# Attention-value products turned around: exponentials loaded as weights, 74 value columns streamed

**Profiler page.** The page is one execution under the profiler, slowest core; times in us unless marked ns, Lnnn a source line. Parts: engine busy times, 40 slices in busy tenths (PEclk is TensorE's granted clock), DMA queues, the critical chain, the costliest instruction groups (busy, mean ns, idle before and its releaser), DMA issues.

```text
span 2168.1 us, 29587 instructions
## 1 busy us (share of the span) xinstructions
PE 2072.3 (96%) x11688; PEld 1721.8 (79%) x11688; DVE 1114.6 (51%) x1951; ACT 1030.6 (48%) x1330; POOL 464.8 (21%) x445
## 2 busy tenths in 40 slices
PE   7899999999999999999986999999999999999998
PEld 4656787787877878778754898989888888989887
DVE  4666777777777777877795232221221312222212
ACT  4465766767667676676676223231322213232311
POOL 3232333233332333323344110101010010101010
PEclk9999999999999999999997999999999999999999
DMA  8453343333443334324522302010010202020100
GB/s 267 131 166 113 107 132 127 110 123 104 131 128 108 121 107 131 128 90 124 204 87 78 131 1 77 1 57 21 11 66 1 77 1 77 1 77 1 55 1 22
DMA packets 106442, 189.55 MB, mean 87 GB/s; under 512 B 23000, under 2 KB 23000, under 8 KB 105792
## 3 DMA queue, kind: packets, MB, share of 16 engines
q1 hardware_dynamic: 102064, 173.77, 25.3%
q0 software_dynamic: 2080, 6.79, 1.1%
q10 hardware_dynamic: 2160, 7.10, 1.0%
HBM read 130.39 MB, written 56.70 MB: 86 GB/s over the span
## 4 chain that ended last, share of the span: by engine, by line
PE 78%; DVE 7%; issue 4%; DMA 4%; ACT 3%; POOL 2%; SPq 1%; ACTq 0%; POOLq 0%; DVEq 0%
PE mm L1482 30%; PE pv L1802 9%; PE pv L1650 7%; PE sct L1805 6%; PE scs L1805 6%; PE mm L1512 4%; PE mm L1544 4%; PE scs L1554 4%; PE sct L1700 3%; DMA ks<-qk_scr 2%; DVE rowneg L1163 2%; DVE e_lo L1320 1%; PE mm L469 1%; PE pv L1660 1%; SPq L508 1%
## 5 line engine op out<-in xcount | busy, mean ns | idle before, releaser
L1163 DVE TENSOR_REDUCE rowneg<-scs 128x1 f32<-128x512 f32 x512 | 346.6, 682 | 221.5 <-PE scs L1554 221.2
L1406 DVE TENSOR_TENSOR h_lo<-g_f,h_hi 128x512 fp32r<-128x512 f32 x144 | 104.5, 726 | 690.3 <-ACT h_hi L1104 690.3
L1101 ACT ACTIVATE g_f<-mm,b_sb 128x512 f32<-128x512 f32 x144 | 99.1, 688 | 671.4 <-PE mm L1482 671.4
L1037 ACT ACTIVATE e_f<-sct 128x1024 f32<-128x1024 f32 x256 | 260.4, 1017 | 125.1 <-PE sct L1700 122.2
L825 POOL TENSOR_TENSOR e_lo<-e_f,e_hi 128x512 fp32r<-128x512 f32 x128 | 169.2, 1322 | 677.4 <-ACT e_hi L1045 677.3
L1482 PE MATMUL mm<-z_hi,w_hi 128*128 128x512 f32 x720 | 285.3, 396 | 2.5 <-DVE z_lo L1313 2.0
L1482 PE MATMUL mm<-z_lo,w_hi 128*128 128x512 f32 x720 | 284.3, 395 | 0.0
L1802 PE MATMUL pv<-w_piece,h_hi 128*128 128x256 f32 x1024 | 278.9, 281 | 0.3 <-DVE h_lo L1406 0.3
L1045 ACT ACTIVATE e_hi<-e_f 128x1024 fp32r<-128x1024 f32 x256 | 270.9, 1058 | 7.1
L1320 DVE TENSOR_TENSOR e_lo<-e_f,e_hi 128x1024 fp32r<-128x1024 f32 (+1 forms) x256 | 257.8, 1007 | 9.3 <-ACT e_hi L1045 9.3
L1554 PE MATMUL scs<-ks,qs 108*128 108x512 f32 x512 | 221.7, 436 | 16.9 <-DVE rowneg L1163 11.8
(11 more groups left out here) (192 smaller groups left out, 4246.6 us busy)
## 6 DMA issues: line engine op xcount, KB each, us to landing
qk_scr<-dense SPq DMA_DIRECT2D x72, 512.0 KB, 3.1
qs<-qk_scr SPq DMA_DIRECT2D x192, 144.0 KB
ks<-qk_scr SPq DMA_DIRECT2D x192, 144.0 KB
xt<-in_x SPq DMA_DIRECT2D x32, 288.0 KB, 4.1
xn<-x SPq DMA_DIRECT2D x32, 288.0 KB, 6.6
xr<-x SPq DMA_DIRECT2D x32, 288.0 KB, 5.8
out_x<-xr SPq DMA_DIRECT2D x32, 288.0 KB, 2.1
res<-in_x SPq DMA_DIRECT2D x28, 288.0 KB, 6.5
```

Source lines behind the costliest of these rows:

```text
L1037: act.activation(e_f[:, unit % 2, :].rearrange("p (k t) -> p k t", k=2), sct[:, :, :], ACT.Exp, scale=SCALE).then_inc(sct_free, 1)
L1163: dve.tensor_reduce(rowneg[:, t, q * HQ + i:q * HQ + i + 1], scs[:, tile % 2, :], AX_X, ALU.max, negate=True).then_inc(scs_free, 1)
L1406: dve.tensor_tensor(h_lo[:, j % 2, :], g_f[:, j % 2, :], f32(h_hi[:, j % 2, :]), ALU.subtract).then_inc(s["h_done"], 1)
```

**Starting point.**

| | before |
|---|---|
| time, median of 3 runs | 2172.34 us |
| profiled execution: time / span | 2169.91 / 2168.1 us |
| TensorE products, busy | 2072.3 us (96%), 11688 instructions |
| TensorE weight loads, busy | 1721.8 us (79%) |
| VectorE / ScalarE / GpSimd busy | 1114.6 / 1030.6 / 464.8 us |
| granted TensorE clock, mean | 0.989 of full speed |
| products with the values, `e_hi` / `e_lo` | 512 x 398 ns / 512 x 401 ns |
| turns of head sums | 512 x 229 ns busy, overlapping |
| copies of head sums on ScalarE | 128 x 588 ns |

**Task.**

```python
mods = (silu(c) @ ada_w + ada_b)[:, None, :]
m0, m1, m2, m3, m4, m5 = split(mods, 6)
y = layer_norm(x) * (1 + m1) + m0
qkv = y @ qkv_w + qkv_b                      # 576 -> 3 * 576
scores = einsum('bhqd,bhkd->bhqk', q, k) / sqrt(36)
attn = softmax(scores, axis=-1)              # 512 x 512 for each of 8 x 16 heads
out = einsum('bhqk,bhkd->bhqd', attn, v)
x = x + m2 * (out @ out_w + out_b)
y = layer_norm(x) * (1 + m4) + m3
x = x + m5 * (gelu(y @ w1 + b1) @ w2 + b2)   # 576 -> 2304 -> 576
```

**Change tried.** For each unit and tile of 256 keys the exponentials become the stationary operand (128 keys x 128 queries at a time) and the 74 columns of `v_sb` stream past. The result comes out as queries x 74, so the ScalarE copy and the TensorE turns of head sums go away. One unit has 16 products (2 halves x 2 key tiles x 4 query tiles) in place of 4. The loads of `w1` go from ScalarE's queue to GpSimd's, some output jobs (`Y`, `X`, `XT`) go to other units, layer norms move by a few units, the last two heads are normalised on VectorE, and an output product waits for its last turned chunk only ahead of its tail.

```diff
-S_UNITS = (5, 6, 10, 12, 14, 15, 18, 20, 22, 26)
+S_UNITS = (5, 8, 10, 12, 14, 15, 18, 20, 22, 26)
...
-    turns, chunks, values = (4, 5, 7, 8, 9), ...
+    turns, chunks, values = (4, 5, 6, 7, 9), ...
...
-        put(12, "XT", 1)
-        for n, unit in enumerate((6, 7, 9, 10, 14, 15, 18, 20)):
+        put(13, "XT", 1)
+        for n, unit in enumerate((7, 8, 10, 12, 14, 15, 18, 20)):
             put(unit, "Y", n // 2, n % 2)
-        for t, unit in enumerate((3, 8, 10, 15)):
+        for t, unit in enumerate((3, 8, 12, 15)):
             put(unit, "X", t)
...
-        def head_out(b, h):
-            act.wait_ge(pv_done, b * UN + 2 * h + 4)
-            if not (isinstance(b, int) and b == 0 and h < 2):
-                act.wait_ge(o_full, b * H + h - 1)
-            act.activation(pv_f[:, h % 2, :], pv[h % 2][0:VW, :], ACT.Copy).then_inc(pvf_done, 1)
...
         def norm(b, h):
-            dve.wait_ge(o_full, b * H + h + 1)
+            dve.wait_ge(pv_done, b * UN + 2 * h + 4)
...
-                    last = pe.matmul(pv[h % 2][0:VW, :], v_sb[:, 2 * pair + kk, h, :],
-                                     e[:, unit % 2, kk * T:(kk + 1) * T],
-                                     start=(pair == 0 and kk == 0 and part == 0),
-                                     stop=(pair == 1 and kk == 1 and part == 1))
+                    for t in range(NT):
+                        at = kk * T + t * P
+                        last = pe.matmul(pv[h % 2][:, MW * t:MW * t + VW], e[:, unit % 2, at:at + P],
+                                         v_sb[:, 2 * pair + kk, h, :],
+                                         start=(pair == 0 and kk == 0 and part == 0 and t == 0),
+                                         stop=(pair == 1 and kk == 1 and part == 1), skip_group_check=True)
             last.then_inc(pv_done, 1)
-        def merge_head(b, h):
-            pe.wait_ge(pvf_done, b * H + h + 1)
-            for t in range(NT):
-                last = pe.transpose(pv[h % 2][:, MW * t:MW * t + VW], pv_f[:, h % 2, t * P:(t + 1) * P],
-                                    ident[0:VW, 0:VW])
-            last.then_inc(o_full, 1)
```

More of the change, by code:

```diff
@@ L89, in put @@
         jobs[unit].append(job)
-    turns, chunks, values = (4, 5, 7, 8, 9), (11, 13, 16, 19, 23, 25, 27, 29), (17, 21, 24, 28)
+    turns, chunks, values = (4, 5, 6, 7, 9), (11, 13, 16, 19, 23, 25, 27, 29), (17, 21, 24, 28)
     if kind == "first":
@@ L184 @@
 PIECE_CHUNKS = (1, 5, 9, 13)
-LN_NEXT = {18: (0,), 22: (1,), 25: (2,), 26: (3,)}, {29: (0,), 30: (1, 2), 31: (3,)}
+LN_NEXT = {18: (0,), 22: (1,), 25: (2,), 26: (3,)}, {28: (0,), 30: (1,)}
+LN_LATE = {0: (2,), 2: (3,)}
 class Uses:
@@ L270, in conditioned_block @@
     res_end = lay.at
-    pv_f = lay.tile("pv_f", [VW, 2, T])
+    lay.at += 2 * T * 4
     o_sum = lay.tile("o_sum", [P, NO, NT, HD])
@@ L428, in conditioned_block @@
     pv_done = sem("pv_done")
-    pvf_done = sem("pvf_done")
     attn_done = sem("attn_done")
-    o_full = sem("o_full")
     rden_done = sem("rden_done")
@@ L637, in body @@
             if kind == "last":
+                neg_rows(b, 3)
                 store_res(b - 1, 3)
@@ L640, in body @@
                 load_m2(b)
-                neg_rows(b, 3)
                 sp.wait_ge(sct_full, b * UN + 24 + 1)
@@ L789, in normalise_head, with load_w1, load_w1_tail @@
                                rden[:, h % NO, :, :].to_broadcast([P, NT, HD]), ALU.mult).then_inc(attn_done, 1)
+        def load_w1(k):
+            pool.dma_start(raw_w1[:, k, :], w1[k * P:(k + 1) * P, :]).then_inc(w1_in[k], 16)
+        def load_w1_tail(half):
+            cols = slice(half * E // 2, (half + 1) * E // 2)
+            pool.dma_start(raw_tail[0:TAIL, :], w1[4 * P:D, cols]).then_inc(tail_in[half], 16)
+            pool.dma_start(raw_tail[TAIL:P, :], w1[4 * P:D, cols]).then_inc(tail_in[half], 16)
         def scale_bias(b):
@@ L859, in body @@
                 if kind == "last":
-                    if unit == 22:
+                    if unit == 4:
+                        for i in range(2):
+                            pool.wait_ge(dense_out[i], slot_writes(b, NC - 1 - i) + 16)
+                        pool.wait_ge(mm_full, uses.full(("V", 0, 1, NT - 1)))
+                        load_w1_tail(0)
+                    if unit in (5, 6, 8, 12):
+                        load_w1((5, 6, 8, 12).index(unit))
+                    if unit == 10:
+                        pool.wait_ge(sems_b["w_lo"], 1)
+                        pool.wait_ge(sems_b["w_hi"], 1)
+                        load_w1_tail(1)
+                    if unit == 24:
                         scale_bias(b)
-                    if 23 <= unit < 23 + NT:
-                        t = unit - 23
+                    if 25 <= unit < 25 + NT:
+                        t = unit - 25
                         if t == 0:
@@ L867, in body @@
             if kind == "last":
-                normalise_head(b, H - 2)
-                normalise_head(b, H - 1)
                 for t in range(NT):
@@ L998, in modulate_b @@
             act.activation(z_hi[:, k, :], g_f[:, k % 2, :], ACT.Copy).then_inc(sems_b["zhi_done"], 1)
[L1000 to L1006, removed]
         def piece_high(n):
@@ L1054, in body @@
                         turned_high(job, uses)
[L1055 to L1068, removed]
                 if kind == "last" and unit in PIECE_UNITS:
@@ L1072, in body @@
                 return
-            head_out(b, H - 1)
             for k in range(NK):
@@ L1354, in body @@
                 maximum(tiles[:1])
+                if kind == "mid":
+                    for t in LN_LATE.get(unit, ()):
+                        normalise(b + 1, xt, rstd_done, xhat_done, t)
                 if kind != "last" and ln:
@@ L1370, in body, with scale_head @@
                 return
+            def scale_head(h):
+                dve.wait_ge(attn_done, b * H + H - 2)
+                dve.wait_ge(rden_done, b * H + h + 1)
+                dve.wait_ge(o_done, b * H + h + 1)
+                dve.tensor_tensor(attn[:, :, h * HD:(h + 1) * HD], o_sum[:, h % NO, :, :],
+                                  rden[:, h % NO, :, :].to_broadcast([P, NT, HD]), ALU.mult).then_inc(attn_done, 1)
             low_half(b * UN + UN - 1, 1)
             norm(b, H - 2)
+            scale_head(H - 2)
             for k in range(NK):
@@ L1375, in body @@
             norm(b, H - 1)
+            scale_head(H - 1)
             def transposed_low(t):
@@ L1384, in body @@
             transposed_low(1)
-            piece_low(N_W1)
             for t in range(NT):
@@ L1390, in body @@
                     transposed_low(t + 2)
+            piece_low(N_W1)
         body(0, "first")
@@ L1532, in turn_attn, with output @@
             last.then_inc(mm_full, 1)
-        def output(job, uses, hi, lo, hi_tail, lo_tail):
+        def output(job, uses, hi, lo, hi_tail, lo_tail, tail=None):
             half = job[2]
@@ L1545, in output @@
                     n += 1
+            if tail is not None:
+                pe.wait_ge(xl_done, tail)
             pe.matmul(acc, hi_tail, wo_hi[:, 4, cols], start=False, stop=False)
@@ L1705, in body @@
                     some_scores(TILES[kind][unit - 1][2:])
[L1706 to L1709, removed]
                 some_scores(tiles[:1])
@@ L1728, in body @@
                         t = job[1]
-                        last_x = max(X_ORDER.index(("X", t)), X_ORDER.index(("XT", t // 2)))
-                        pe.wait_ge(xl_done, (b - 1) * len(X_ORDER) + last_x + 1)
-                        output(job, uses, ax_hi, ax_lo, axt_hi[:, t % 2, :], axt_lo[:, t % 2, :])
+                        turned = [(b - 1) * len(X_ORDER) + X_ORDER.index(x) + 1 for x in (("X", t), ("XT", t // 2))]
+                        pe.wait_ge(xl_done, turned[0])
+                        output(job, uses, ax_hi, ax_lo, axt_hi[:, t % 2, :], axt_lo[:, t % 2, :], max(turned))
                 for job in JOBS[kind].get(unit + 1, ()):
@@ L1742, in body @@
             product(b, UN - 1)
-            merge_head(b, H - 2)
             pe.wait_ge(yb_done, b * 2 * NT + 1)
@@ L1746, in body @@
                 transpose_b(0, k)
-            merge_head(b, H - 1)
             def transpose_attn(t):
```

**Effect.** Run time went up by 6.2%.

The changed kernel takes 2307.09 us (median of 4 runs, 2303.63 to 2307.79) beside 2170.86 us before (4 runs): ratio 1.0625, 95% interval 1.0606 to 1.0643. That is slower by 136 us; 2330 was predicted.

The account below looks back on a forecast made before the run. TensorE was taken to bound attention: +218 us for products, -28 for turns, -11 for score products behind them, about -25 of waits, sum +154 us; predicted 2330 us, range 2285 to 2440.

Parts of the forecast that it names:

- Price of a load, read from gaps: Attention's value products on TensorE: loads bound them at 0.112 us each, 1.79 us per unit, 459 us in all, 218 us more.
- The way to the other side: Value products: consecutive loads overlap, one per 0.055 us; products cost 225 us, kernel about 2120 us; faster overall given 0.12.
- load and stream add up: Value products: load and stream do not overlap, 0.14 us each, some 115 us more; no chance of its own given.
- Turns and the products behind them: TensorE in attention: 128 groups of four turns vanish, 28 us; score products behind them find their load hidden, 11 us.
- ScalarE's copies: ScalarE in attention: the change removes these copies, which are off the path, so they add nothing to the sum.
- Waits given back: TensorE's waits between 90 and 1200 us, about 57 us: about 25 vanish, for low halves (13.3 us) and some maxima.
- Moved jobs: Output jobs and weight loads put in other places: worth a few us at most.

**Why the prediction was right.**

The prediction said slower, at 2330 us; it became 2307 us. The main cause is the load of the exponentials as weights: with 128 float32r columns to load for each short product, one product follows another only every 0.107 us, and its stream of 74 columns carries no price beside that. Sixteen products of a unit take 1.71 us from start to start and replace four that took 0.94 us. Three measurements show it. With 64 columns loaded instead of 128 for the low halves, and the same streams, eight products fell from 0.90 to 0.47 us and the kernel to 2214.3 us. With 128 or 38 columns streamed past the same loads, eight products took 0.84 and 0.86 us. And with the old products, copies and turns put back into the new schedule the kernel took 2167.0 us, so the moved jobs are not the cause.

**Price of a load, read from gaps: right, with two errors that cancel.** The prediction took 0.10 to 0.11 us from places where nothing hid a load: after an idle stretch, a score product lasted 0.50 us and not 0.40, and the next came 0.33 us later instead of 0.235. It estimated 0.112 us per product, 1.79 us per unit. Measured: 0.107 us and 1.71 us, so this term was 20 us too large over the 256 units. What it left out is the load of the long product behind the short ones: the two score products there take 0.54 us instead of 0.47, some 18 us over 256 units. The prediction read such a load behind the turns, but put it at nothing behind the new products. That the two errors cancel was luck. The Trainium skill, page "TensorE: Matmul & The Clock Gate", section "LDWEIGHTS (loading the stationary operand)", gives a load's time as its columns over 1.2, in ns. Worked out from that, as an estimate, 128 columns take 107 ns and 64 take 53 ns; from product to product the traces have 0.107 us, which agrees, and 0.059 us, which is 6 ns more. The same page of the Trainium skill, section "Back-to-back issue gap", states about 81 ns per product of 128 columns in a sustained stream of loads and products; for float32r and 128 loaded columns the trace differs, with 0.105 us.

**The way to the other side: did not happen.** It was that consecutive loads of float32r columns overlap as the turns do, one per 0.055 us, which would have given 2120 us. A turn also loads 128 columns, but of plain float32, over 74 partitions and in transpose mode; its pace doesn't carry over, and which of the three makes the difference was not tried. Nor did load and stream add up, at 0.14 us each, which would have given some 115 us more: products that stream 128 columns instead of 74 still follow each other every 0.105 us.

**Turns and the products behind them: of the right size.** The turns cost 0.22 us per head, 28 us in all, and the load that showed in the score product behind each was put at 11 us. The turns are gone, and the mean of that score product fell from 436 to 415 ns, which is 11 us over 512 of them; an estimated 1 us of it belongs to idle stretches that vanished. ScalarE's copies, 75 us of busy time, were said to be off the path; no run removes them alone, but the sum below closes to some 10 us without them.

**Waits given back: mis-sized by 20 us.** The prediction counted 57 us of TensorE's waits between 90 and 1200 us (the trace has it idle for 62 us there) and let 25 us of them vanish. Until the last product with values TensorE was idle for 73.3 us before and for 28.6 us after, so 45 us vanished: 22 us of it up to the end of the seventh image and 22 us in the last. In the last image no projections fill the units; there TensorE idled 27.8 of 130.8 us, 10.4 us of it for the low halves from VectorE, 5.5 us for a DMA and 3.1 us for GpSimd's quarter of the low halves. The added work of TensorE filled those gaps, which is why this image grew by less than the others (+11 us against +18).

**The clock: not in the sum.** In the last image the granted clock fell from 0.93 to 0.82. As an estimate that is 0.18 x 143.4 = 26 us at 0.82, against 0.07 x 130.8 = 9 us before, so some 17 us of the loss. For the sum of the changes: TensorE's busy time up to the last product with values rose by 182.7 us, idle time fell by 44.7 us, together +138 us. The terms of the prediction make +179 us of busy time (218 - 28 - 11). With what was measured in their place they make 176 (197 for the products, 18 for the score products behind them, -28, -11), and with the clock 193, which is some 10 us more than the 182.7. About half of that can be the load that shows behind an idle stretch, 0.1 us each time: there were 75 such stretches before and 30 after, an estimate of 5 us. The rest I can't assign. Against the predicted +154 us, then, three things lowered the time: the products cost 20 us less, 20 us more of waits vanished, and some 10 us stay in part unassigned. Two that were in no term raised it: 18 us of loads and 17 us of clock. That makes +139 us, and +137 was measured between the two profiled executions. The forecast came this close partly because these errors offset each other.

**Moved jobs: worth a few us at most, as said.** With the old products, copies and turns in the new schedule the kernel took 2167.0 us beside 2170.9 us: by the medians the moves gave 4 us.

**What to carry to other kernels.**

Before you exchange stationary and streamed operand, price both sides of each product: here it cost the larger of its load and its stream, and 128 float32r columns loaded (0.107 us) cost a little less than half of 512 streamed (0.235 us). Turning 4 x (74 loaded, 512 streamed) into 16 x (128 loaded, 74 streamed) left 28 us of turns out and paid some 200 us in loads that nothing hid. The price of a load that is normally hidden can be read in the profile of before, at the first product after an idle stretch and at a long product behind short ones; and where an engine bounds only part of a phase, look at each image by itself, since added work costs less where it falls into idle time.

**What the runs showed of the hardware.**

- Short products behind a load of float32r columns follow each other every 0.107 us with 128 loaded columns and every 0.059 us with 64, while the turns, which load 128 plain float32 columns over 74 partitions and stream 74, follow each other every 0.055 us. The load of 128 float32r columns is recorded with 188 to 198 ns whether the next start comes after 0.107 or after 0.23 us, so its duration doesn't tell its price; the distance between starts does.
- The granted clock fell to half for a stretch in which TensorE is shown as busy almost throughout. The view by stretches of the kernel after (length, busy us of products and their count, granted clock):

```profile
1260.00:1275.00 15.00, 14.46 (x95) 0.84 0.08 28
1275.00:1320.00 45.00, 42.02 (x178) 0.50 0.15 38
```

  In the stretch from 1275 us on, at the lower of its two levels (1.2 GHz), 16 products take 3.27 us and not 1.71, 0.204 us each, so the price behind a load of 128 columns doubles as well:

```profile
1278.36 1.75 PE L1653 MATMUL pv<-v_sb,e_hi 128*128 128x74 f32 x8
1279.92 1.90 PE L1653 MATMUL pv<-v_sb,e_lo 128*128 128x74 f32 x8
1281.63 1.20 PE L1695 MATMUL sct<-qs,ks 110*128 110x512 f32 x2
```

  What came before was the end of the last image, where the units from 1262 us on hold little but scores and the short products: the clock fell at 1271 us, and from 1260 to 1271 us TensorE had been busy for 10.8 of 11 us. The kernel before fell to 0.54 too, from 1140 to 1150 us, but there TensorE was busy for 5.15 of 10 us. With 128 and 38 columns streamed in place of 74 the clock fell at the same place and stood at 0.50 as long, from about 1273 to 1326 us (1271 to 1325 us in the kernel after). Which activity led to the drop in the kernel after was not tried and stays open.
